# Transposing loads in place of TensorE's turns of the routed rows

## The diff under test

The load of a tile becomes three transfers from SyncE: two transposing ones that write the high and the low half straight into `xT`, and a plain one that brings the row numbers, 4 bytes for each row. TensorE's turns and VectorE's copies are left out, and the first map waits for the three transfers. `xT` has 8 places in place of 4; a load waits as well until the first map has read the place. Rows in device memory grow from 516 to 544 bytes. The hunks left out only rename columns and drop the two semaphores.

```diff
@@ -51,7 +51,8 @@
 TURN_AT = 2
 ROUTE_AT = 4
 COUNT_AT = 7
-RW = 2 * D + 2
+RW = 2 * D + 16
+LOAD_PARTS = 3
 REGION = NT * P + TP
 SPARE = NE * REGION
 RESULTS = TOPK * NT * P
@@ -151,7 +152,7 @@
     def mark_first(self, pool, own):
 
         xs, result_place = self.env["xs"], self.env["result_place"]
-        own(pool.tensor_copy(xs[:, :, 2 * D:].bitcast(mybir.dt.int32), result_place[:, 0].unsqueeze(2)))
+        own(pool.tensor_copy(xs[:, :, 2 * D:2 * D + 2].bitcast(mybir.dt.int32), result_place[:, 0].unsqueeze(2)))
 
     def find_scales(self, pool, own, c):
 
...
@@ -1578,8 +1579,8 @@
         net_i = sb("net_i", [P, EXP_TILES], i32)
         tile_row_i = sb("tile_row_i", [P, EXP_TILES], i32)
         fill_i = sb("fill_i", [P, NE], i32)
-        xg = sb("xg", [P, LOADS, HT, RW], fp16)
-        xT = sb("xT", [P, RING, 2 * TP], fp16)
+        result_row = sb("result_row", [P, LOADS, HT, 2], fp16)
+        xT = sb("xT", [P, LOADS, 2, TP], fp16)
         hs = sb("hs", [P, 2, FC * TP])
         hh = sb("hh", [P, RING, FC * TP], fp16)
         hl = sb("hl", [P, RING, FC * TP], fp16)
...
@@ -1629,8 +1630,13 @@
             for k in range(EXP_TILES):
                 if k >= LOADS:
                     sp.wait_ge(s_store[k % LOADS], HT * landed(k, 0))
+                    sp.wait_ge(hidden, tiles(BASE_TILES + k - LOADS + 1))
                 at = sp.value_load(tile_row_i[0:1, k:k + 1], min_val=0, max_val=SPARE + (UNUSED - 1) * TP)
-                sp.dma_start(xg[:, k % LOADS], xg_d[bass.ds(at, TP), :].rearrange("(t p) d -> p t d", p=P)
+                for h in range(2):
+                    sp.dma_start_transpose(xT[:, k % LOADS, h], xg_d[bass.ds(at, TP), h * D:(h + 1) * D]
+                                           ).then_inc(s_load[k % LOADS], 16)
+                sp.dma_start(result_row[:, k % LOADS],
+                             xg_d[bass.ds(at, TP), 2 * D:2 * D + 2].rearrange("(t p) d -> p t d", p=P)
                              ).then_inc(s_load[k % LOADS], 16)
 
         @block.gpsimd
@@ -1655,7 +1661,7 @@
                 pool.wait_ge(y_done, tiles(BASE_TILES + k + 1))
                 for t in range(HT):
                     pool.indirect_dma_start(
-                        out=yt_d, out_offset=bass.IndirectOffsetOnAxis(ap=xg[:, k % LOADS, t, 2 * D:].bitcast(u32), axis=0),
+                        out=yt_d, out_offset=bass.IndirectOffsetOnAxis(ap=result_row[:, k % LOADS, t].bitcast(u32), axis=0),
                         in_=ys[:, k % LOADS, t], in_offset=None).then_inc(s_store[k % LOADS], 16)
             for j in range(LOADS):
                 pool.wait_ge(s_store[j], HT * 16 * (rd + 1) * len(range(j, EXP_TILES, LOADS)))
@@ -1775,12 +1781,6 @@
                 place_last()
                 find_gates()
 
-            def copy_turned(i):
-                k = i - BASE_TILES
-                dve.wait_ge(turned, routed_tiles(k + 1))
-                dve.wait_ge(hidden, tiles(i - RING + 1))
-                dve.tensor_copy(xT[:, k % RING], psX[k % 2][:, 0:2 * TP]).then_inc(copied, 1)
-
             def take_low(i):
                 dve.wait_ge(high, tiles(i + 1))
                 dve.scalar_tensor_tensor(hl[:, i % RING], hs[:, i % 2], scal[:, 4:5], hh[:, i % RING],
@@ -1801,8 +1801,6 @@
 
             take_low(0)
             for i in range(TILES):
-                if is_expert(i + 3):
-                    copy_turned(i + 3)
                 if i + 1 < TILES:
                     take_low(i + 1)
                 if is_expert(i):
@@ -1824,17 +1822,6 @@
 
         @block.tensor
         def _(pe):
-            def turn(i):
-                k = i - BASE_TILES
-                pe.wait_ge(s_load[k % LOADS], landed(k, 1))
-                if k >= 2:
-                    pe.wait_ge(copied, routed_tiles(k - 1))
-                for h in range(2):
-                    for t in range(HT):
-                        at = (h * HT + t) * P
-                        last = pe.transpose(psX[k % 2][:, at:at + P], xg[:, k % LOADS, t, h * D:(h + 1) * D], ident16[:])
-                last.then_inc(turned, 1)
-
             weights_at = {}
 
             def first_map(i):
@@ -1844,13 +1831,13 @@
                     k = i - BASE_TILES
                     e = pe.value_load(net_i[0:1, k:k + 1], min_val=0, max_val=(NE - 1) * NET_COLS)
                     weights_at[i] = e
-                    pe.wait_ge(copied, routed_tiles(k + 1))
+                    pe.wait_ge(s_load[k % LOADS], LOAD_PARTS * landed(k, 1))
                 for c in range(FC):
                     for k, (a, b) in enumerate(((0, 0), (0, 1), (1, 0))):
                         out = psH[i % 2][:, c * TP:(c + 1) * TP]
                         if is_expert(i):
                             last = pe.matmul(out, W1[:, bass.ds(e + (a * F + c * P), P)],
-                                             xT[:, (i - BASE_TILES) % RING, b * TP:(b + 1) * TP], start=(k == 0), stop=(k == 2))
+                                             xT[:, (i - BASE_TILES) % LOADS, b], start=(k == 0), stop=(k == 2))
                         else:
                             at = NE * NET_COLS + a * F + c * P
                             last = pe.matmul(out, W1[:, at:at + P], xr[:, i * HT:(i + 1) * HT, b * D:(b + 1) * D],
@@ -1883,8 +1870,6 @@
             for i in range(TILES):
                 if i + 2 == BASE_TILES:
                     pe.wait_ge(s_slots, 2 * rd + 2)
-                if is_expert(i + 2):
-                    turn(i + 2)
                 if rd == 0 and i + 1 == BASE_TILES:
                     pe.wait_ge(prep.split_low, 2 * NETS)
                 if i + 1 < TILES:
```

More of the change, by code:

```diff
@@ L178, in scatter @@
                 pool.wait_ge(scattered[0][2 * m + h], 16 * T * (self.rd + 1))
-                own(pool.tensor_copy(xs[:, tiles, 2 * D:].bitcast(mybir.dt.int32), result_place[:, r, tiles].unsqueeze(2)))
+                own(pool.tensor_copy(xs[:, tiles, 2 * D:2 * D + 2].bitcast(mybir.dt.int32), result_place[:, r, tiles].unsqueeze(2)))
             own.settle()
@@ L1231, in make_filler @@
         own.settle()
-        pool.iota(self.filler[:, 0:FILLERS * HT, 2 * D:].bitcast(mybir.dt.int32), [[P, FILLERS * HT], [0, 1]], base=RESULTS,
+        pool.iota(self.filler[:, 0:FILLERS * HT, 2 * D:2 * D + 2].bitcast(mybir.dt.int32), [[P, FILLERS * HT], [0, 1]], base=RESULTS,
                   channel_multiplier=1).then_inc(self.filler_made, 1)
@@ L1475, in hybrid @@
             "stats_ready", "scales_ready", "xf_ready", "high_ready", "split", "turned_rows", "copied_rows", "routed",
-            "logits_ready", "picked", "counted", "placed", "s_diff", "s_tanh", "s_slots", "s_filled", "turned", "copied",
+            "logits_ready", "picked", "counted", "placed", "s_diff", "s_tanh", "s_slots", "s_filled",
             "hidden", "silued", "high", "low", "mapped", "y_done")}
@@ L1593, in experts @@
             "scattered", "s_diff", "s_tanh", "s_slots", "s_filled", "s_load", "s_store", "placed", "picked", "logits_ready"))
-        turned, copied, hidden, silued, high, low, mapped, y_done = (sems[k] for k in (
-            "turned", "copied", "hidden", "silued", "high", "low", "mapped", "y_done"))
+        hidden, silued, high, low, mapped, y_done = (sems[k] for k in (
+            "hidden", "silued", "high", "low", "mapped", "y_done"))
         s_dve = ctx.enter_context(nc.semaphore(f"ffn{rd}_s_dve"))
```

## The computation

```python
def _L0_ffn_ref(hidden_states, router_w, base_w1, base_w2, exp_w1, exp_w2):
    ...
    base = jax.nn.silu(x @ base_w1) @ base_w2
    logits = x @ router_w
    probs = jax.nn.softmax(logits, axis=-1)
    top_w, top_i = jax.lax.top_k(probs, TOP_K)
    top_w = top_w / jnp.sum(top_w, axis=-1, keepdims=True)
    combine = jnp.zeros((T, E), dtype=x.dtype).at[jnp.arange(T)[:, None], top_i].set(top_w)
    h_mid = jax.nn.silu(jnp.einsum('th,ehf->etf', x, exp_w1))
    e_out = jnp.einsum('etf,efh->eth', h_mid, exp_w2)
    moe_out = jnp.einsum('eth,te->th', e_out, combine)
    out = base + BETA * moe_out
```

## Baseline

| | |
|---|---|
| median of 3 runs | 905.28 us (904.13 to 905.59) |
| profiled execution, time | 905.4 us |
| profiled execution, span | 903.7 us |
| mean granted TensorE clock | 0.876 |
| TensorE busy | 662.1 us (73%) |
| VectorE busy | 563.4 us (62%) |
| ScalarE busy | 448.4 us (50%) |
| GpSimd busy | 459.7 us (51%) |
| turns of routed rows, TensorE (L1835) | 312 matmuls, 30.8 us busy |
| copies of turned rows, VectorE (L1782) | 78, 32.3 us busy |

### Its profile

The page is one execution under the profiler, slowest core; times in us unless marked ns, Lnnn a source line. Parts: engine busy times, 40 slices in busy tenths (PEclk is TensorE's granted clock), DMA queues, the critical chain, the costliest instruction groups (busy, mean ns, idle before and its releaser), DMA issues. The chain is left out here.

```text
span 903.7 us, 17510 instructions
## 1 busy us (share of the span) xinstructions
PE 662.1 (73%) x5854; PEld 491.4 (54%) x5854; DVE 563.4 (62%) x1236; ACT 448.4 (50%) x605; POOL 459.7 (51%) x548
## 2 busy tenths in 40 slices
PE   2498898884775999990589889883369129999920
PEld 1244444443674999990235455543259119999910
DVE  4287885763792676661668888664676107667616
ACT  1245565664753777770242332104658207777714
POOL 5632455766643566662324443224477744666630
PEclk9699998997986999996699999986569659999965
DMA  7900000001122133322101000000031122323209
GB/s 209 263 1 0 1 1 24 24 24 35 37 72 71 58 93 91 91 70 62 33 16 45 26 23 0 1 1 1 16 91 49 50 65 60 94 86 93 79 32 270
DMA packets 69214, 53.30 MB, mean 59 GB/s; under 512 B 8656, under 2 KB 62672, under 8 KB 68880
## 3 DMA queue, kind: packets, MB, share of 16 engines
q1 hardware_dynamic: 54064, 29.95, 12.7%
q0 software_dynamic: 9088, 18.70, 6.2%
q10 hardware_dynamic: 5984, 3.61, 1.3%
HBM read 29.47 MB, written 24.87 MB: 60 GB/s over the span
## 5 line engine op out<-in xcount | busy, mean ns | idle before, releaser
L1657 POOL DMA_INDIRECT yt<-ffn_ys,ffn_xg x156 | 158.0, 1013 | 107.9 <-DVE ffn_ys L1800 82.9
L1670 ACT ACTIVATE ffn_hs<-ffn_psH,scal 128x1024 f32<-128x1024 f32 x110 | 122.5, 1114 | 130.9 <-PE ffn_psH L1856 72.3
L1870 PE MATMUL ffn_psY<-W,ffn_hh 128*128 (+1 forms) x1760 | 167.9, 221 | 12.8 <-DVE ffn_hl L1786 12.8
L1786 DVE SCALAR_TENSOR_TENSOR ffn_hl<-ffn_hs,scal,ffn_hh 128x1024 f16<-128x1024 f32 x110 | 141.2, 1283 | 37.9 <-ACT ffn_hh L1676 35.1
L182 POOL DMA_INDIRECT xg<-xs,slots x128 | 136.1, 1063 | 56.4 <-issue 33.3
L1870 PE MATMUL ffn_psY<-W,ffn_hl 128*128 (+1 forms) x880 | 160.1, 221 | 0.0
L1870 PEld LDWEIGHTS ffn_psY<-W,ffn_hh 128*128 128x128 f16 x1760 | 144.8, 99 | 19.9 <-DVE ffn_hl L1786 12.6
L1676 ACT ACTIVATE ffn_hh<-ffn_hs,scal 128x1024 f16<-128x1024 f32 x110 | 126.4, 1149 | 3.6
L1852 PE MATMUL ffn_psH<-ffn_xT,W 128*128 128x256 f16 x936 | 115.2, 273 | 0.0
L1852 PEld LDWEIGHTS ffn_psH<-ffn_xT,W 128*128 x936 | 86.4, 98 | 10.7 <-issue 0.5
L1870 PEld LDWEIGHTS ffn_psY<-W,ffn_hl 128*128 128x128 f16 x880 | 86.9, 99 | 0.0
(11 more groups left out here) (226 smaller groups left out, 1152.7 us busy)
## 6 DMA issues: line engine op xcount, KB each, us to landing
ffn_xg<-xg SPq DMA_DIRECT2D x78, 129.0 KB
staged_w<-in_exp_w SPq DMA_DIRECT2D x16, 256.0 KB, 4.9
rows<-yt SPq DMA_DIRECT2D x16, 256.0 KB, 3.1
fin_rows<-yt SPq DMA_DIRECT2D x16, 256.0 KB, 5.4
yt<-ffn_ys,ffn_xg POOLq DMA_INDIRECT x156
xg<-filler SPq DMA_DIRECT2D x16, 129.0 KB
X<-in_x SPq DMA_DIRECT2D x8, 256.0 KB, 4.5
xg<-xs,slots POOLq DMA_INDIRECT x128, 2.3
```

Source lines behind the costliest of these rows:

```text
L1657: pool.indirect_dma_start(out=yt_d, out_offset=bass.IndirectOffsetOnAxis(ap=xg[:, k % LOADS, t, 2 * D:].bitcast(u32), axis=0), in_=ys[:, k ...
L1670: act.activation(hs[:, i % 2], psH[i % 2][:], ACT.Silu, scale=scal[:, 3:4]).then_inc(silued, 1)
L1786: dve.scalar_tensor_tensor(hl[:, i % RING], hs[:, i % 2], scal[:, 4:5], hh[:, i % RING], ALU.mult, ALU.subtract).then_inc(low, 1)
L1870: last = pe.matmul(psY[i % 2][:, t * D:(t + 1) * D], h[:, i % RING, rows], w, start=(c == 0 and k == 0), stop=(c == FC - 1 and k == 2))
```

## Measured

The kernel now needs 8.9% more time.

The changed kernel takes 986.2 us (981.7 to 988.7) against 905.0 us before: 1.089 times as long, 95% interval 1.084 to 1.094. It is slower by 81 us.

A forecast was written before the change was run, and what follows sets the result against it. The prediction took TensorE to bound the expert stages, before and after the change. From 905.3 us it took 17 us for the turns and added 1 us for the round starts: 889 us, range 881 to 985 us.

The forecast's parts named there:

- TensorE stays the limit: In the routed tiles, TensorE still sets the pace at 2.70 us per tile; ScalarE needs 2.25 us of that.
- The transfers fit if a turned piece costs about what a plain one does: Per routed tile, three times the load's 0.9 us on the transfer engines stays under 2.7 us, given similar piece prices.
- 17 us from the turns: Removing TensorE's four turns per routed tile wins 0.22 us each, 78 x 0.22 = 17 us, all on the path.
- 0.5 us lost at the start of each round: Load latency, hidden elsewhere, shows at the start of both rounds and adds 0.5 us twice.
- The rival: Slow transposing transfers or their issue pace routed tiles at 3.9 us, 983 us in all; chance of slower 0.46.

## Looking back

### Why the prediction was wrong

**The outcome.** 889 us was forecast, a gain, with a range of 881 to 985 us and the chances at 0.50 for faster and 0.46 for slower. It is 986 us against 905 us before, slower, just past the upper end.

**The main cause is SyncE's issuing.** With two transposing issues of 1.154 us (median) in place of one plain issue of 0.378 us, a third issue of 0.44 us for the row numbers, and about 0.9 us around them, SyncE needs 3.8 us per routed tile at its steadiest and 4.0 us on average, where TensorE needs 2.8 to 2.9 us. TensorE starves, and the tiles come every 3.98 us in place of 2.91 us; over 78 tiles that makes 83 us, and 81 us were measured. SyncE never waited for a free place in this stretch. Joining the two transposing loads into one instruction, with the same bytes to the same places, brought the kernel to 892.3 us, 94 us back. The joint issue took 1.21 us.

**"TensorE stays the limit", the step that failed.** The forecast compared TensorE's 2.70 us per tile with the other compute engines and the transfer engines' share, and noted that SyncE would have three issues for one, two of them transposing. It put no term for SyncE's time into the sum, which left it at nothing. The rows allowed a floor: three at the plain price are 1.13 us, with room. The transposing issue cost three times the plain one, and the register loads and waits of a tile, hidden before, came on top: 3.8 to 4.0 us of SyncE per tile in all.

**"The transfers fit if a turned piece costs about what a plain one does" held.** With the joint load, tiles came every 2.8 us with the transfer engines at 0.44 to 0.51 of their time, at most 1.4 us of a tile, where up to 2.7 us had been allowed. The Trainium skill, Advanced Engine Details and Errata, section X-Bar Transpose (TRN2), says that transposing transfers are as fast as regular ones. The trace agrees only roughly: with one transposing load and no row numbers the engines' share was 0.38 at 89 GB/s, and with plain loads 0.31 at 88 GB/s. The difference never became the limit. The issue is another matter, 1.15 us against 0.38 us.

**"17 us from the turns" was oversized, though the turns were on the path.** The forecast took 0.22 us of TensorE per tile for the turns, all of it to be won. With the joint load the kernel gained 13 us (905.5 to 892.3), TensorE being busy for 68 us of 70 again and SyncE hardly faster, and with the row-number load left out too, where TensorE alone set the pace, it gained 12 us (893.8). A tile took 2.81 us there, a gain of 0.10 us. The trace shows why at the join before a first map: with the turns 0.29 us passed on average from the start of the last matmul of a second map to that of the first map, and without them 0.15 us. The turns had covered a gap in TensorE's own queue. The trace has the sequencer's register instruction for the expert's weights at 353.05 us in that gap, between matmuls at 352.91 and 353.14 us; in the kernel before it ran at 331.16 us, beneath the turns of 331.10 to 331.32 us. No run changed these instructions, so that reading is not tested by itself.

**"0.5 us lost at the start of each round" had no row, and the sign was wrong.** The turns gave 8 us by the pace of the tiles, and the rest of the 12 to 13 us came at the starts: the first result was copied 13.6 us after the first load in place of 16.8 us, and 12.4 in place of 15.7 us in the second round, in the kernel with the joint load and no row numbers. By the traces the first turn had held up the base net's last maps, in the first round for 10.3 us, while it waited for its load; no run tests this alone. So 892 us with the joint load, near the forecast's 889 us, is in part luck: one term was too large and another had the wrong sign.

**The rival was right.** It said that slow transposing transfers or their issue would pace the stage at 3.9 us per tile, 983 us in all. Measured were 3.98 us and 986 us. It was the issue, not the transfer. The 3.9 us came from no row, so that the number came so close is luck; the path was right. The upper end of the range stood at the rival's own time plus 2 us, which left no room for its spread.

**The other parts.** The kernel before with only the rows widened to 544 bytes took 905.2 us, so the padding is free. With the 4-byte row-number load left out of the changed kernel it took 932.5 us: that load's turn on SyncE was worth 54 us while SyncE was the limit, and nothing measurable once the two transposing loads had become one.

### What to carry to other kernels

When a change moves work to transfers, sum the issues of the issuing engine per tile as carefully as the compute engines', with its waits and register loads, and hold that against the pace of the stage. Give a new kind of issue a price before trusting a free queue, and put as much as possible into one instruction: here twice the data cost 0.06 us more. The Trainium skill, DMA: Bandwidth & Descriptors, section Rules for kernel authors, advises to coalesce many small transfers into one large one; the step from 986 us to 892 us agrees. And when instructions are taken from a full engine, look at what its sequencer was doing behind them, as they may have been hiding it.

### What the runs showed of the hardware

- The issue of a transposing load of 256 rows by 128 columns in fp16 held SyncE 1.15 us, and one of 256 rows by 256 columns 1.19 to 1.21 us; a plain one 0.38 to 0.44 us. The first ones of a round, with no load of a tile ahead of them, took as long.
- With one transposing load per tile the transfer engines were at 0.51 with the row numbers and at 0.38 without them between 330 and 400 us, and at 0.44 and 0.35 between 790 and 850 us, at 85 to 89 GB/s and nearly the same pace. So the 256 pieces of 4 bytes took about 0.1 of the engines' time, a quarter to a third of what all the rest took.
- TensorE's granted clock was 1.00 in this stretch before and with the joint load, and 0.86 to 0.93 in the changed kernel, where TensorE stood idle between tiles. The changed kernel was paced by SyncE there, and its tiles came every 3.98 to 3.99 us in both rounds, with the clock at 0.93 in one window and 0.86 in another; so the lower clock is no part of the explanation.
